# Chains of the next head pair placed into the chunk loop of the pair before it, and an earlier signal for the silu

## The edit

The pairs are software-pipelined. `_chain` is split into steps (load, key projection, tanh, second tanh and exp, query projection and its tanh, VectorE chain, query product), 5 per head in the prelude and 8 in own subtiles. `_pair_chunks` records them between the chunks of the previous pair, 10 or 16 steps over 8 chunks. The first pair's chain and the last pair's chunks stand alone. `qh` and `krem` get four slots, the decay factors are copied to `dec4`, `kdec` shares the buffer of `Em`, and `th1q` the buffer of `th1` (so in own subtiles the second tanh and exp now come ahead of the query projection's tanh). In `_gphase` the matmuls into bank 0 now signal by themselves, and the silu waits for those alone.

```diff
-        for hp in range(H // 2):
-            self._head_pair(sidx, own, hp, fm_tok, vc_tok)
+        self._pctx = {}
+        self._run_pairs(own, fm_tok, vc_tok)
...
+    def _run_pairs(self, own, fm_tok, vc_tok):
+        s = self
+        prev = None
+        for hp in range(H // 2):
+            ctx = {"sS0": s.sS.n, "hp": hp}
+            fill = self._pair_front(own, hp, fm_tok, ctx)
+            if prev is None:
+                for f in fill:
+                    f()
+            else:
+                self._pair_chunks(own, prev, fill, vc_tok)
+                self._pair_post(own, prev)
+            if own:
+                self._scores_pair(hp, ctx)
+            self._pctx[hp] = ctx
+            prev = hp
+        self._pair_chunks(own, prev, [], vc_tok)
+        self._pair_post(own, prev)
...
+    def _pair_chunks(self, own, hp, fill, vc_tok):
+        s = self
+        ctx = self._pctx[hp]
+        fill = list(fill)
+        nf = len(fill)
         for c in range(NCH):
-            for i, h in enumerate(heads):
-                self._chunk(own, h, i, c, ctx, vc_tok)
+            for i, h in enumerate((2 * hp, 2 * hp + 1)):
+                self._chunk(own, h, i, hp, c, ctx, vc_tok)
+            take = (nf * (c + 1)) // NCH - (nf * c) // NCH
+            for _ in range(take):
+                fill.pop(0)()
+        for f in fill:
+            f()
...
+                v.tensor_copy(s.dec4[:, sd4:sd4 + NCH],
+                              s.Ep[:, so + CH - 1:so + SUB:CH])
...
-            dec = s.Ep[:, so + c * CH + CH - 1:so + c * CH + CH]
+            dec = s.dec4[:, sd4 + c:sd4 + c + 1]
...
                 for k in range(16):
-                    t.matmul(s.ps[:, 0, :], s.wA[:, wbuf * D + k * 128:wbuf * D + (k + 1) * 128],
-                             s.fm0[:, k * SUB:(k + 1) * SUB], start=(k == 0), stop=(k == 15))
+                    ins = t.matmul(s.ps[:, 0, :],
+                                   s.wA[:, wbuf * D + k * 128:wbuf * D + (k + 1) * 128],
+                                   s.fm0[:, k * SUB:(k + 1) * SUB], start=(k == 0), stop=(k == 15))
+                s.sT.inc(ins)
...
-            def sl(sc, tok_h=tok_h):
+            def sl(sc, tok_h=tok_h - 1):
                 sc.wait_ge(s.sT.h, tok_h)
...
-                v.wait_ge(s.sT.h, s.w2_used)
+                v.wait_ge(s.sT.h, max(tok_h, s.w2_used))
```

More of the change, by code:

```diff
@@ L120, in __init__ @@
         self.th1 = sb("th1", [128, 2 * SUB], BF16)
[L121 to L124, removed]
+        self.qh = sb("qh", [128, 4 * SUB], BF16)
+        self.kdec = self.Em
+        self.krem = sb("krem", [128, 4 * SUB], BF16)
+        self.dec4 = sb("dec4", [128, 4 * NCH], F32)
         self.krtm = sb("krtm", [128, 2 * 128], BF16)
@@ L180, in __init__ @@
         self.projbank_free = [0, 0]
+        self.projbank_freeS = [0, 0]
         self.sc_free = 0
@@ L453, in _vproj, with _pair_front, _chain_steps @@
         return s.sV.n
-    def _head_pair(self, sidx, own, hp, fm_tok, vc_tok):
+    def _run_pairs(self, own, fm_tok, vc_tok):
         s = self
-        heads = (2 * hp, 2 * hp + 1)
-        ctx = {"sS0": s.sS.n}
-        for i, h in enumerate(heads):
[L460 to L465, removed]
-                self._chunk(own, h, i, c, ctx, vc_tok)
-        for i, h in enumerate(heads):
-            s.p_stt[h] = ctx[("stt", i)]
-            s.slot_state_free[i] = ctx[("stt", i)]
-            if own:
[L471 to L478, removed]
+        prev = None
[8 more added lines that the diff above has]
+                self._pair_post(own, prev)
+            if own:
+                self._scores_pair(hp, ctx)
[3 more added lines that the diff above has]
+        self._pair_post(own, prev)
+    def _pair_front(self, own, hp, fm_tok, ctx):
+        fill = []
+        for i, h in enumerate((2 * hp, 2 * hp + 1)):
+            fill += self._chain_steps(own, h, i, hp, fm_tok, ctx)
+        return fill
+    def _chain_steps(self, own, h, i, hp, fm_tok, ctx):
         self.tag = "chain"
@@ L483, in _chain @@
         so = i * SUB
[L485 to L522, removed]
+        so4 = ((hp % 2) * 2 + i) * SUB
@@ new lines, in _chain_steps, with ldk, f @@
+        sd4 = ((hp % 2) * 2 + i) * NCH
+        steps = []
+        def ldk():
+            def f(gp, h=h, wbuf=wbuf, own=own):
+                gp.wait_ge(s.sT.h, max(s.wk_used[wbuf], s.w13_used[wbuf]))
+                gp.wait_ge(s.wbS.h, s._wb_tok[wbuf])
+                s.wkS[wbuf].pre(gp)
+                s.wkS[wbuf].dma(gp.dma_start(s.wB[:, wbuf * D:(wbuf + 1) * D],
+                                             s.wk_t[h, :, :]))
+                if own:
+                    gp.wait_ge(s.sT.h, max(s.wq_used[wbuf], s.w13_used[wbuf]))
+                    s.wqS[wbuf].pre(gp)
+                    s.wqS[wbuf].dma(gp.dma_start(s.wA[:, wbuf * D:(wbuf + 1) * D],
+                                                 s.wq_t[h, :, :]))
+            self.G(f)
+            ctx[("wk", i)] = s.wkS[wbuf].n
+            ctx[("wq", i)] = s.wqS[wbuf].n
@@ L523, in qmm, with fmm, f @@
+        steps.append(ldk)
+        def fmm():
+            tok_wk = ctx[("wk", i)]
+            def f(t, pb=pb, wbuf=wbuf, tok_wk=tok_wk, fm_tok=fm_tok):
+                t.wait_ge(s.wkS[wbuf].h, tok_wk)
+                t.wait_ge(s.sS.h, max(fm_tok, s.projbank_freeS[pb]))
+                t.wait_ge(s.sV.h, s.projbank_free[pb])
                 for k in range(16):
                     ins = t.matmul(s.ps[:, pb, :],
-                                   s.wA[:, wbuf * D + k * 128:wbuf * D + (k + 1) * 128],
+                                   s.wB[:, wbuf * D + k * 128:wbuf * D + (k + 1) * 128],
@@ L528, in qmm @@
                 s.sT.inc(ins)
[L529 to L534, removed]
-                sc.wait_ge(s.sS.h, s.sS.n)
[L536 to L580, removed]
@@ L581, in _chain, with th1e, f @@
-        self.V(chain_v)
-        if own:
-            def qv(v, so=so, pb=pb, tok_th1q=tok_th1q):
-                v.wait_ge(s.sS.h, tok_th1q)
+            self.T(f)
+            s.wk_used[wbuf] = s.sT.n
+            ctx[("fmm", i)] = s.sT.n
+        steps.append(fmm)
+        def th1e():
+            tok_fmm = ctx[("fmm", i)]
+            def f(sc, so=so, pb=pb, tok_fmm=tok_fmm):
+                sc.wait_ge(s.sT.h, tok_fmm)
+                sc.wait_ge(s.sS.h, s.sS.n)
+                s.sS.inc(sc.activation(s.th1[:, so:so + SUB], s.ps[:, pb, :],
+                                       AF.Tanh, scale=0.5))
+            self.S(f)
+            ctx[("th1", i)] = s.sS.n
@@ new lines, in _chain_steps, with th2u, f @@
+        steps.append(th1e)
+        def th2u():
+            def f(sc, so=so):
+                sc.wait_ge(s.sS.h, s.sS.n)
+                sc.activation(s.th2[:, so:so + SUB], s.th1[:, so:so + SUB], AF.Tanh,
+                              scale=0.25, bias=0.25)
+                s.sS.inc(sc.activation(s.usb[:, so:so + SUB], s.th1[:, so:so + SUB],
+                                       AF.Exp, scale=-0.5, bias=-0.5))
+            self.S(f)
+            ctx[("th2", i)] = s.sS.n
+        steps.append(th2u)
@@ new lines, in _chain_steps, with qmm, f, th1qe @@
+        if own:
+            def qmm():
+                tok_wq = ctx[("wq", i)]
+                tok_th1 = ctx[("th1", i)]
+                def f(t, pb=pb, wbuf=wbuf, tok_wq=tok_wq, tok_th1=tok_th1):
+                    t.wait_ge(s.wqS[wbuf].h, tok_wq)
+                    t.wait_ge(s.sS.h, tok_th1)
+                    for k in range(16):
+                        ins = t.matmul(s.ps[:, pb, :],
+                                       s.wA[:, wbuf * D + k * 128:wbuf * D + (k + 1) * 128],
+                                       s.fm0[:, k * SUB:(k + 1) * SUB],
+                                       start=(k == 0), stop=(k == 15))
+                    s.sT.inc(ins)
+                self.T(f)
+                s.wq_used[wbuf] = s.sT.n
+                ctx[("qmm", i)] = s.sT.n
+            steps.append(qmm)
+            def th1qe():
+                tok_qmm = ctx[("qmm", i)]
+                tok_th2 = ctx[("th2", i)]
+                def f(sc, so=so, pb=pb, tok_qmm=tok_qmm, tok_th2=tok_th2):
+                    sc.wait_ge(s.sT.h, tok_qmm)
+                    sc.wait_ge(s.sS.h, max(tok_th2, s.sS.n))
+                    s.sS.inc(sc.activation(s.th1[:, so:so + SUB], s.ps[:, pb, :],
+                                           AF.Tanh, scale=0.5))
+                self.S(f)
+                ctx[("th1q", i)] = s.sS.n
+            steps.append(th1qe)
@@ L586, in qv, with chainv, f @@
+        def chainv():
+            tok_th2 = ctx[("th2", i)]
+            def f(v, so=so, so4=so4, sd4=sd4, i=i, tok_th2=tok_th2):
+                v.wait_ge(s.sS.h, tok_th2)
+                v.wait_ge(s.sT.h, s.chain_free[i])
                 v.wait_ge(s.sV.h, s.sV.n)
-                s.sV.inc(v.scalar_tensor_tensor(s.usb[:, so:so + SUB], s.th1q[:, so:so + SUB],
-                                                1.0, s.ps[:, pb, :], OP.add, OP.mult))
```

(146 more changed lines are left out.)

## The program it belongs to

```python
q = silu(x @ Wq.T); f = sigmoid(x @ Wk.T); log_f = log_sigmoid(f); v = x @ Wv.T
# per head, for each chunk of 64 tokens; A = cumsum(log_f) inside the chunk
q_dec, k_dec = qc * exp(Ac), kc * exp(-Ac)
scores = where(tril, q_dec @ k_dec.T, 0)
o = scores @ vc + q_dec @ S
k_rem = kc * exp(A_last - Ac)
S = exp(A_last)[..., None] * S + k_rem.T @ vc
...
g = silu(x @ w1[e].T) * (x @ w3[e].T)          # per expert, 8 blocks of 128 columns
y += (g @ w2[e].T) * weight[e]
```

## Baseline

| what | value |
|---|---|
| time, median of 3 runs | 9048.66 us (9039.15 to 9680.41) |
| profiled execution, its own time | 9048.66 us |
| its span on the slowest core (8 cores: 8979.5 to 9046.8) | 9046.8 us |
| PE busy | 5637.7 us, 62% |
| DVE busy | 2360.5 us, 26% |
| ACT busy | 1153.8 us, 13% |
| granted TensorE clock, mean | 0.79 of full |
| chain that ended last | PE 49%, DVE 15%, DMA 15%, issue 9%, ACT 9% |
| PE waits for the f32 expert weights `w_t` (first pass only) | 456.5 us |

### Profiler output for the unedited kernel

How to read it: one execution, slowest core, us unless ns; L and a number is a source line. 1 busy time by engine, 2 the same in 40 slices (tenths; PEclk the granted TensorE clock), 3 DMA queues, 4 the chain that set the end, 5 groups by cost and what they waited for, 6 DMA issues and landing times.

```text
span 9046.8 us, 86057 instructions; the slowest of 8 cores (8979.5 to 9046.8 us)
## 1 busy us (share of the span) xinstructions
PE 5637.7 (62%) x26192; PEld 2585.4 (29%) x26192; DVE 2360.5 (26%) x7156; ACT 1153.8 (13%) x2288; POOL 276.3 (3%) x522
## 2 busy tenths in 40 slices
PE   4454544555665565565687776556777765677776
PEld 3131322322222222232233334223333332233332
DVE  3534344344101010134211112442111124311111
ACT  1111111111001000111111111110111111111111
POOL 0000000000000000000000000000000000000000
PEclk8676766766887787776799988668989976789988
DMA  4231322322875767532323323223222232222332
GB/s 80 33 56 28 61 40 50 57 40 39 168 162 125 175 146 161 130 64 47 89 98 112 112 107 89 40 38 114 103 103 107 98 82 42 58 93 105 112 112 93
DMA packets 203966, 806.76 MB, mean 89 GB/s; under 512 B 22272, under 2 KB 22288, under 8 KB 189200
## 3 DMA queue, kind: packets, MB, share of 16 engines
q0 software_dynamic: 77008, 331.42, 21.6%
q1 hardware_dynamic: 126528, 469.82, 14.1%
HBM read 1002.51 MB, written 130.02 MB: 125 GB/s over the span
## 4 chain that ended last, share of the span: by engine, by line
PE 49%; DVE 15%; DMA 15%; issue 9%; ACT 9%; SPq 2%; DVEq 1%; POOL 1%; ACTq 1%; POOLq 0%
PE ps L76 47%; DMA wB<-w_t 3%; DMA wB<-w3c 3%; DMA wC<-w_t 3%; DVE Ep L76 2%; DVE Em L76 2%; DVE Ssb L76 2%; PE psb L76 2%; DVE krem L76 2%; ACT sqb L76 2%; DMA w2c<-wC 2%; SPq L76 2%; DMA w3c<-wB 2%; ACT kdec L76 1%; ACT krem L76 1%
## 5 line engine op out<-in xcount | busy, mean ns | idle before, releaser
L76 PE MATMUL ps<-fm,wA 128*128 128x512 bf16 x5632 | 1381.7, 402 | 1175.7 <-DMA wB<-w_t 456.5
L76 PE MATMUL ps<-fm,wB 128*128 128x512 bf16 x6656 | 1625.0, 402 | 32.4 <-DMA wB<-wk_t 29.6
L76 PEld LDWEIGHTS ps<-fm,wA 128*128 128x128 bf16 x5632 | 551.9, 102 | 2004.0 <-issue 1485.0
L76 DVE TENSOR_TENSOR vcb<-sqb,ps 128x512 bf16<-128x512 bf16 x288 | 198.1, 688 | 2935.2 <-ACT sqb L76 2935.2
L76 PEld LDWEIGHTS ps<-fm,wB 128*128 128x128 bf16 x6656 | 677.2, 102 | 916.4 <-issue 218.8
L76 PE MATMUL ps<-ob,vcb 128*128 128x512 bf16 x2304 | 654.1, 421 | 266.5 <-ACT kdec L76 133.5
L76 ACT ACTIVATE sqb<-ps 128x512 bf16<-128x512 f32 x352 | 209.7, 596 | 2932.3 <-PE ps L76 2932.3
L76 PE MATMUL ps<-wC,fm 128*128 128x256 bf16 x4096 | 509.6, 290 | 117.3 <-DVE vcb L76 94.5
L76 PE MATMUL ps<-wC,vcb 128*128 128x512 bf16 x2304 | 520.8, 379 | 0.0
L76 DVE SCALAR_TENSOR_TENSOR Ssb<-Ssb,Ep,ps 128x128 f32<-128x128 f32 x1024 | 355.8, 347 | 576.9 <-PE ps L76 535.9
L76 PE MATMUL ps<-vcb,krtm 64*128 64x128 bf16 x1024 | 268.2, 262 | 369.5 <-ACT krtm L76 232.6
(11 more groups left out here) (91 smaller groups left out, 3269.8 us busy)
## 6 DMA issues: line engine op xcount, KB each, us to landing
wA<-w1c SPq DMA_DIRECT2D x216, 512.0 KB, 3.7
wB<-w3c SPq DMA_DIRECT2D x216, 512.0 KB, 4.6
wC<-wv_t POOLq DMA_DIRECT2D x64, 1024.0 KB, 9.8
wB<-wk_t POOLq DMA_DIRECT2D x128, 512.0 KB, 5.7
ob<-w2c SPq DMA_DIRECT2D x108, 512.0 KB, 5.4
wC<-w2c SPq DMA_DIRECT2D x108, 512.0 KB, 9.0
wA<-w_t POOLq DMA_DIRECT2D x72, 512.0 KB, 7.5
wB<-w_t POOLq DMA_DIRECT2D x72, 512.0 KB, 10.4
```

The lines of the kernel that those rows point to most:

```text
L76: ins = getattr(eng, name)(*a, **k)
```

## Forecast, written ahead of the run

Between blocks of the experts' bf16 passes TensorE was taken as the limit, waiting for the silu; in attention, in-order engines. 9049 - 235 + 70 = 8884 us, taken as 8870 us for blocks keeping the fast clock; range 8780 to 8990.

## Timing with the edit

Run time went down by 1.8%.

The changed kernel takes 0.9821 of the time before, 95% interval 0.9756 to 0.9887. On the 9048.66 us from which I predicted, that ratio is 8887 us; I had forecast 8870 us (0.9803), with 8780 to 8990 as the range. In many executions of both kernels one die ran at a lower granted clock and took longer, so the medians over all executions are 9016.42 us for the changed kernel, which is above my range, and 9157.61 us for the one before, while the ratio is taken from the others (changed kernel: 8860.59 to 8980.86 us).

A forecast was written before the change was run, and what follows sets the result against it.

The forecast's parts named there:

- the forecast's plain sum: Whole kernel: 9049 us before, less 235 us in the experts, plus 70 us in attention, gives 8884 us.
- the price of attention: Attention: 28 own pairs at +2.2 us and 28 prelude pairs at +0.3 us cost 70 us.
- The prelude pair: Attention's prelude: a pair goes from 36.3 to 14.5 + 2 x 5.9 + 12.8 - 2.5 = 36.6 us, nothing gained.
- The own pair: Attention's own subtiles: a pair goes from 54.5 to 56.7 us, with three matmul blocks exposed at 5.9 us each.
- the fourth hides under the first head's chain, which costs the loop 2.8 us net: Own pair: the fourth matmul block runs beneath the first head's VectorE chain, which adds 2.8 us net to the loop.
- some blocks may keep the fast clock: Attention: some inserted matmul blocks keep full speed over the short chunks between, taking the forecast from 8884 to 8870 us.
- Experts: Three bf16 passes: silu gaps of 1.1 us go, 63 a pass, saving 210 to 230 us; first pass 10 at most.
- Attention costs time although two idle engines are overlapped: Chunk loop: engines run in order, so an inserted chain or block stops it for its length less 2 to 3 us.
- Blocks start slow: Attention: a matmul block inserted after chunks at clock 0.50 starts slow and takes 5.9 us.
- The way to a slower kernel: Inserted blocks all at half clock, 6.8 us each, and late bf16 loads: about 9100 us; chance of slower 0.03.

## Review

### Why the prediction was right or wrong

**The main cause of the outcome.** The gain is that of the silu's earlier signal, cut by what the interleaving of the pairs costs. On one chip the median core of a die at full granted clock took 8989.0 us before, 8739.6 us with the signal alone (-249 us) and 9103.5 us with the interleaved pairs alone (+114 us). With both it is 8848.2 against 8998.8 us (-151 us), and the whole program's ratio is 0.9821. The mechanism was forecast, and 8884 us, the forecast's plain sum, is within 3 us of the 8887 us that the ratio gives. Even so the measured median of 9016.42 us lies above the range of 8780 to 8990 us.

**The steps that failed.** The first is the base of the sum. It started from 9048.66 us, the median of three executions, and put at nothing what lengthens others: over 13 executions the same kernel's median is 9157.61 us, 109 us more. Why a die runs at the lower clock stays open. The second is the price of attention, put at 70 us. By the stages of the changed kernel it is 35 us in the prelude, where 8 us were forecast (28 pairs at 0.3), and 72 us in the four own subtiles, where 62 were (28 at 2.2): 107 us; with the interleaving alone the whole cost was 114 us. Its terms:

- The prelude pair was put at 36.6 us and took 37.5. Its two blocks were as forecast (11.8 us); what other engines do during an inserted step was taken as 2.5 us and comes out at 14.5 + 11.8 + 12.8 - 37.5 = 1.6 us.
- The own pair was put at 56.7 us and took 58.0. The failed step is "the fourth hides under the first head's chain, which costs the loop 2.8 us net": the gap that holds this chain grew by 6.9 us. The 5.3 us of VectorE work that ran under the old matmul blocks was only the part of the chains that fell in that window; the whole chain of a head takes 8.3 us after (VectorE, 5705.95 to 5714.21 in the timeline of core 0). The three exposed blocks cost 16.0 us, less than the 17.7 forecast.
- The step from 8884 to 8870 us, "some blocks may keep the fast clock", was wrong: in the medians none did.

**Experts: right.** The prediction said that TensorE waits about 1.1 us per block for the silu, that 63 such gaps a pass go, and that the stalls for loads and the first pass stay; in all 235 us. Measured: an expert's seven block periods fell from 56.9 to 48.3 us, a bf16 pass by about 82 us, 246 us for three; the 7 waits for `w3c` stayed (118.0 and 119.7 us); the first pass stayed within the cores' spread. The term was about 5% low: the block's period shrank by 1.2 us (8.12 to 6.91), a little more than the gap of 1.05 us before it.

**Attention costs time although two idle engines are overlapped: right.** The prediction said that a step put between two chunks stops the loop for nearly its whole length, because every engine runs in order. The intervals between the state updates of an own pair show it: the one to chunk 0 fell from 38.2 to 18.6 us, and those to chunks 1, 3, 4 and 7 grew by 5.8, 5.5, 6.9 and 4.7 us, some 23 us for 19.6 won. With the same steps put behind the chunks the own pair took 51.0 us in place of 58.0, and the kernel 8658.74 us in one execution.

**Blocks start slow: right.** The prediction took 5.9 us for each inserted block. Measured were 6.3, 6.1, 5.9 and 5.3 us (own) and 6.3 and 5.5 us (prelude), where only the first of a pair was slow before (5.5 and 5.7 us; the others 3.6). With the blocks recorded side by side all but the first took 3.6 us again. Once ScalarE's steps were out of the way too, the prelude pair took 36.0 us as the mean, in place of 37.5, and 36.1 before. So the slow starts account for the prelude's loss, as far as the changed places of the small steps don't, and without them the interleaving there is worth nothing.

**What was missed.** The change also moved the second tanh and exp ahead of the query projection's tanh. I had described this and given it no price. With it and the silu's signal, without interleaving, the own pair took 50.5 us in place of 54.7 and the kernel 0.9535 of the time before. So the order of pairs that the interleaving should be held against is not 54.7 us but 51: in that order the first head's chain runs under the second head's matmuls. Put between chunks, the same chain stops the loop (the 6.9 us above) and has only one block under it.

**The other side.** The way to a slower kernel (all inserted blocks at half clock throughout, 6.8 us each, and late bf16 loads) did not happen: in the medians no block took more than 6.3 us, and the waits for `w3c` stayed while a block's period fell to 6.91 us.

### What to carry to other kernels

A signal behind the first half of a double matmul group is cheap and took a 1.2 us gap out of each of some 190 repetitions; look for consumers that wait for more than they read. Before one loop's work is recorded inside another's, add up what each engine would have to hold back: here a block of about 6 us between two chunks delayed the next chunk by 5.5 to 5.8 us, and the overlap to beat is the one that the plain order already has. Where a matmul block is moved out of a dense stretch, price it at the slow clock that it will start with, and read first whether the order of the small steps alone gives the gain.

### What the runs showed of the hardware

Sixteen matmuls of 128x512 took 3.6 us within a dense stretch and 5.1 to 6.3 us after sparse chunks or a wait; the granted clock was 0.68 in such a block of 5.30 us, and 1.00 in an expert block (6.91 us for 32 matmuls, with the silu's signal alone). The chunk loop before ran at a granted clock of 0.50, which is 1.2 GHz of 2.4. So a slow start costs 1.5 to 2.7 us a block here, and the change raised PE's busy time on core 0 by 268 us with not one matmul more: more busy time was no progress.

The Trainium skill, page "TensorE: Matmul & The Clock Gate", Part 1, gives 426.7 ns from start to start of such matmuls at the lower level and 215.7 ns at the upper; a block of 3.62 us agrees with the upper one ((3.62 - 0.38) / 15 = 0.216 us, with 0.38 us for the last matmul itself). The same page calls the ramp's penalty under 1% of a typical kernel's span. What the change added is 268 us of busy time, 3% of the span; how much of it is lost time no run isolates for the whole kernel. With the blocks recorded side by side and ScalarE's steps moved, the median core took 8794.6 us in place of 8848.2, which is 0.6%.

The order of ScalarE's small steps has a price of the same size: five activations ahead of one copy of 0.27 us made TensorE wait 3.88 us, and the tanh and exp taken ahead of the query projection let the VectorE chain start 8.4 us after a pair's first matmul in place of 12.6.
